# Small-head attention: heads in row groups of the array, exponentials over two banks, maxima over one

## The edit

Each head of a group gets a row group of its own, at partitions 0, 32, 64 and 96. The stacks are a quarter as large, and nothing is padded with zeros. A score product contracts 24 or 12 rows and a transposed product 26 or 14, where it was 96 and 128. The transposed scores now take four banks, and one exponential reads two banks, 1024 columns. The scores take two banks instead of four. The maxima are split before the transpose instead of after it, and ScalarE copies them out of PSUM. A group is loaded by eight DMAs instead of two. The stacks' memsets change with the layout. Ends of semaphore counts and their names are left out here.

```diff
@@ -295,7 +295,7 @@
 
 def small_head_stacks(g):
 
-    return (g.sb("q_stack", [P, 4, 4, T], F32R), g.sb("k_stack", [P, 4, 4, T], F32R),
+    return (g.sb("q_stack", [P, 4, T], F32R), g.sb("k_stack", [P, 4, T], F32R),
             g.sb("v_group", [P, 4, T // P, P], F32))
 
 
@@ -325,13 +325,9 @@
 
         @block.gpsimd
         def _(pool):
-            qs, ks, vg = stacks
-            nc.gpsimd.memset(ks[:].bitcast(F32), 0.0).then_inc(s["zeros"].sem, 1)
-            nc.gpsimd.memset(vg[:], 1.0).then_inc(s["zeros"].sem, 1)
-            nc.gpsimd.memset(qs[:, 2:4].bitcast(F32), 0.0).then_inc(s["zeros"].sem, 1)
-            pool.wait_ge(s["zeros"].sem, s["zeros"].at(3))
-
-            nc.gpsimd.memset(ks[MAX_ROW:MAX_ROW + 2].bitcast(F32), 1.0).then_inc(s["zeros"].sem, 1)
+            _, ks, vg = stacks
+            nc.gpsimd.memset(ks[:].bitcast(F32), 1.0).then_inc(s["ones"].sem, 1)
+            nc.gpsimd.memset(vg[:], 1.0).then_inc(s["ones"].sem, 1)
 
         @block.tensor
         def _(pe):
...
 
-
-            after(nc.vector.memset(stacks[0][:, 0:2].bitcast(F32), 0.0))
             if rope:
                 dve.wait_ge(s["dma"].sem, s["dma"].at(16))
...
     s = g.s
     heads = P // hd
     NG = B * heads // 4
     K1 = 3 * hd
+    K2 = K1 + 2
     KT = T // P
     TILES = 4 * KT
+    PAIRS = TILES // 2
     DIVIDE = 5 if differential else 2
     BODY = 4
-    q_scr = g.scratch["q"].rearrange("(e r) t -> e r t", r=K1)
-    k_scr = g.scratch["k"].rearrange("(e r) t -> e r t", r=K1)
+    LOADS = 16 * 8
+    ROWS = 16 * 2
+    q_scr, k_scr = g.scratch["q"], g.scratch["k"]
     HD_V = 8
     PAIR = 2 if differential else 1
     v_part, out_part = by_part(g.v_tok, heads // 16), by_part(g.att_tok, heads // 16)
     WIDTH = 4 // PAIR * HD_V
     qs, ks, vg = stacks
     with g.sb("probs", [P, KT, 4, T], F32) as probs, \
-         g.sb("neg_max", [P, 2, TILES], F32) as neg_max, \
-         g.sb("max_parts", [TILES, 2, 2, P], F32) as max_parts, \
+         g.sb("neg_max", [P, 2, 4, KT], F32) as neg_max, \
+         g.sb("max_parts", [P, 2, 2, TILES], F32) as max_parts, \
+         g.sb("max_rows", [2 * TILES, 2, P], F32) as max_rows, \
          g.sb("raw", [P, 2, T], F32) as raw, \
          g.sb("recip", [P, KT, 4], F32) as recip, \
          g.sb("second", [P, 2, KT, 2, HD_V], F32) as pair_t, \
-         g.pb("scores", [P, 4, T], F32) as sc_ps, \
-         g.pb("scoresT", [P, 2, T], F32) as st_ps, \
+         g.pb("scores", [P, 2, T], F32) as sc_ps, \
+         g.pb("scoresT", [P, 2, 2, T], F32) as st_ps, \
          g.pb("values", [P, T], F32) as o_ps, \
          g.pb("rawT", [P, KT, 4, 32], F32) as rt_ps, \
          nc.Block() as block:
-        mt_ps = rt_ps[:].rearrange("p t j r -> p (t j r)")[0:TILES, 0:P]
-        SPLIT = 5
+        mt_ps = rt_ps[:].rearrange("p t j r -> p (t j r)")[0:2 * TILES, 0:P]
+        TURN = 5
 
         def group(i, p, d=0):
...
@@ -477,23 +466,30 @@
                 for p in range(BODY):
                     step(i, p)
 
+        def tile(t):
+
+            return t // 4, (t + 2) % 4
+
         @block.sync
         def _(sp):
             def step(i, p):
                 if at := group(i, p, 3):
                     gi, gp, n = at
 
-                    sp.wait_ge(s["st"].sem, s["st"].at(TILES * (n - 3)))
+                    sp.wait_ge(s["st"].sem, s["st"].at(PAIRS * (n - 3)))
                     for dst, src in ((qs, q_scr), (ks, k_scr)):
-                        sp.dma_start(dst[0:K1, gp].bitcast(F32), src[bass.ds(n * 4, 4)].rearrange("e r t -> r e t")
-                                     ).then_inc(s[f"load{gp}"].sem, 16)
+                        for j in range(4):
+                            sp.dma_start(dst[32 * j:32 * j + K1, gp].bitcast(F32),
+                                         src[bass.ds(n * 4 * K1 + j * K1, K1)]).then_inc(s[f"load{gp}"].sem, 16)
                 if at := group(i, p, 1):
                     gi, gp, n = at
 
-                    sp.wait_ge(s["max_split"].sem, s["max_split"].at(n + 1))
+                    sp.wait_ge(s["max_rows"].sem, s["max_rows"].at(n + 1))
                     for r in range(2):
-                        sp.dma_start(qs[MAX_ROW + r:MAX_ROW + r + 1, gp].bitcast(F32)
-                                     .rearrange("o j (t q) -> o (j t) q", t=KT), max_parts[:, gp % 2, r]).then_inc(s[f"rows{gp % 2}"].sem, 16)
+                        sp.dma_start(qs[K1 + r:K1 + r + 97:32, gp].bitcast(F32)
+                                     .rearrange("j (t q) -> j t q", t=KT),
+                                     max_rows[r * TILES:(r + 1) * TILES, gp % 2]
+                                     ).then_inc(s[f"rows{gp % 2}"].sem, 16)
 
             steps(sp, step)
 
...
@@ -519,22 +515,28 @@
         def _(act):
             def step(i, p):
                 cur = group(i, p)
-                for t in range(TILES):
+                for u in range(PAIRS):
                     if cur:
                         _, _, n = cur
-                        kt, j = t // 4, t % 4
-                        act.wait_ge(s["st"].sem, s["st"].at(TILES * n + t + 1))
+                        kt, j = u // 2, 2 * (u % 2)
+                        act.wait_ge(s["st"].sem, s["st"].at(PAIRS * n + u + 1))
                         if j == 0:
 
                             act.wait_ge(s["pv"].sem, s["pv"].at(KT * (n - 1) + kt + 1))
-                        nc.scalar.activation(probs[:, kt, j], st_ps[:, t % 2], ACT.Exp, scale=scale
+                        nc.scalar.activation(probs[:, kt, j:j + 2], st_ps[:, u % 2], ACT.Exp, scale=scale
                                              ).then_inc(s["exp"].sem, 1)
-                    if t == 4 and (at := group(i, p, -1)):
+                    if u == 2 and (at := group(i, p, -1)):
                         gi, gp, n = at
                         act.wait_ge(s["pv"].sem, s["pv"].at(KT * (n + 1)))
                         act.wait_ge(s["rawT"].sem, s["rawT"].at(n - 1))
                         nc.scalar.activation(raw[:, gp % 2], o_ps[:], ACT.Identity,
                                              bias=g.den_eps(hd)).then_inc(s["raw"].sem, 1)
+                    if u == TURN // 2 + 1 and (at := group(i, p, 1)):
+                        gi, gp, n = at
+                        act.wait_ge(s["maxT"].sem, s["maxT"].at(n + 1))
+
+                        act.wait_ge(s[f"rows{gp % 2}"].sem, s[f"rows{gp % 2}"].at(gi * 2 * ROWS + ROWS * (gp // 2)))
+                        nc.scalar.activation(max_rows[:, gp % 2], mt_ps, ACT.Copy).then_inc(s["max_rows"].sem, 1)
 
             steps(act, step)
 
...
@@ -570,23 +572,26 @@
                 for t in range(TILES):
                     if ahead:
                         _, gp, n = ahead
+                        qt, j = tile(t)
                         dve.wait_ge(s["scores"].sem, s["scores"].at(TILES * n + t + 1))
                         if t == 0:
-                            dve.wait_ge(s["maxT"].sem, s["maxT"].at(n - 1))
-                        nc.vector.tensor_reduce(neg_max[:, gp % 2, t:t + 1], sc_ps[:, t % 4], X, ALU.max,
+                            dve.wait_ge(s["max_split"].sem, s["max_split"].at(n - 1))
+                        nc.vector.tensor_reduce(neg_max[:, gp % 2, j, qt:qt + 1], sc_ps[:, t % 2], X, ALU.max,
                                                 negate=True).then_inc(s["max"].sem, 1)
-                    if t == SPLIT and next_:
+                    if t == 0 and next_:
                         _, gp, n = next_
-                        dve.wait_ge(s["maxT"].sem, s["maxT"].at(n + 1))
-
-                        dve.wait_ge(s[f"rows{gp % 2}"].sem, s[f"rows{gp % 2}"].at(next_[0] * 64 + 32 * (gp // 2)))
-                        nc.vector.tensor_copy(max_parts[:, gp % 2, 0].bitcast(F32R), mt_ps
+                        dve.wait_ge(s["max"].sem, s["max"].at(TILES * (n + 1)))
+                        dve.wait_ge(s["maxT"].sem, s["maxT"].at(n - 1))
+                        nc.vector.tensor_copy(max_parts[:, gp % 2, 0].bitcast(F32R),
+                                              neg_max[:, gp % 2].rearrange("p j t -> p (j t)")
                                               ).then_inc(s["max_hi"].sem, 1)
-                    if t == SPLIT + 1 and next_:
+                    if t == 1 and next_:
                         _, gp, n = next_
                         dve.wait_ge(s["max_hi"].sem, s["max_hi"].at(n + 1))
-                        nc.vector.tensor_tensor(max_parts[:, gp % 2, 1], mt_ps, max_parts[:, gp % 2, 0],
-                                                ALU.subtract).then_inc(s["max_split"].sem, 1)
+                        nc.vector.tensor_tensor(max_parts[:, gp % 2, 1],
+                                                neg_max[:, gp % 2].rearrange("p j t -> p (j t)"),
+                                                max_parts[:, gp % 2, 0], ALU.subtract
+                                                ).then_inc(s["max_split"].sem, 1)
```

(52 more changed lines are left out.)

## The computation

```python
# block 0
s = jnp.einsum('bhtd,bhsd->bhts', q, k) / scale
m = jnp.max(s, axis=-1, keepdims=True)
e = jnp.exp(s - m)
num = jnp.einsum('bhts,bhsd->bhtd', e, v)
den = jnp.sum(e, axis=-1, keepdims=True) + EPS
out = (num / den)
...
# block 2
def attend(qh, kh):
    scores = jnp.einsum('bthd,bshd->bhts', qh, kh) * SCALE
    p = jax.nn.softmax(scores, axis=-1)
    return jnp.einsum('bhts,bshe->bthe', p, v12)
attn1 = attend(q1, k1)
attn2 = attend(q2, k2)
...
a = attn1 - lam * attn2
```

## Where the time went without the edit

| | before |
|---|---|
| median of 3 runs | 2286.44 us (2284.1 to 2289.15) |
| profiled execution, span | 2284.4 us |
| TensorE busy | 2015.5 us (88%) |
| VectorE busy | 1397.3 us (61%) |
| ScalarE busy | 1199.0 us (52%) |
| 1430 to 1600 us (block 2's loop): PE, DVE, ACT busy | 168.1, 136.0, 115.6 of 170 us, granted clock 1.00 |
| 75 to 90 us (block 0, first scores): PE, DVE, ACT busy | 15.0, 14.4, 0.0 of 15 us, granted clock 0.50 |

### One profiled run, no edit

The page is one execution under the profiler, slowest core; times in us unless marked ns, Lnnn a source line. Parts: engine busy times, 40 slices in busy tenths (PEclk is TensorE's granted clock), DMA queues, the critical chain, the costliest instruction groups (busy, mean ns, idle before and its releaser), DMA issues. The chain is left out here.

```text
span 2284.4 us, 34114 instructions
## 1 busy us (share of the span) xinstructions
PE 2015.5 (88%) x10034; PEld 1327.6 (58%) x10034; DVE 1397.3 (61%) x2608; ACT 1199.0 (52%) x2148; POOL 368.9 (16%) x346
## 2 busy tenths in 40 slices
PE   4699978998799999999898975999999967986897
PEld 3344436776688888887477742444444422643775
DVE  5677724765655555554167767878888832714676
ACT  3266666776433333333554451666666655345543
POOL 3000004432211111110033340000000000001333
PEclk8699998999899999998989985999999987987998
DMA  3311001210000000000022103000000000000220
GB/s 136 98 30 29 22 16 58 77 55 19 13 8 6 7 7 7 7 5 11 5 91 73 62 24 111 16 16 15 18 15 15 12 1 1 1 0 21 89 76 37
DMA packets 44533, 74.76 MB, mean 33 GB/s; under 512 B 8256, under 2 KB 26360, under 8 KB 40840
## 3 DMA queue, kind: packets, MB, share of 16 engines
q1 hardware_dynamic: 44448, 73.70, 10.5%
HBM read 58.78 MB, written 13.92 MB: 32 GB/s over the span
## 5 line engine op out<-in xcount | busy, mean ns | idle before, releaser
L530 ACT ACTIVATE probs<-scoresT 128x512 f32<-128x512 f32 x768 | 430.5, 598 | 302.9 <-PE scoresT L631 295.7
L576 DVE TENSOR_REDUCE neg_max<-scores 128x1 f32<-128x512 f32 x768 | 488.9, 683 | 146.5 <-PE scores L625 144.3
L625 PE MATMUL scores<-k_stack,q_stack 96*128 96x512 f32 x768 | 344.3, 463 | 56.3 <-DMA k_stack<-scratch_k 56.3
L1035 PE MATMUL up_ps<-h_parts,w_up_parts 128*128 128x512 f32 x1200 | 323.4, 423 | 39.6 <-POOL w_down_parts L1233 33.5
L631 PE MATMUL scoresT<-q_stack,k_stack 128*128 128x512 f32 x768 | 330.6, 434 | 5.3 <-ACT probs L530 5.2
L1035 PEld LDWEIGHTS up_ps<-h_parts,w_up_parts 128*128 128x128 f32 x1200 | 243.0, 205 | 105.7 <-issue 40.5
L625 PEld LDWEIGHTS scores<-k_stack,q_stack 96*128 96x128 f32 x768 | 152.6, 199 | 242.0 <-DVE neg_max L576 163.0
L1171 DVE TENSOR_TENSOR hidden_parts<-hidden,hidden_parts 128x512 fp32r<-128x512 f32 x232 | 192.2, 849 | 78.5 <-ACT hidden_parts L1092 73.9
L631 PEld LDWEIGHTS scoresT<-q_stack,k_stack 128*128 128x128 f32 x768 | 144.4, 189 | 118.5 <-ACT probs L530 106.9
L607 PE MATMUL values<-probs,v_group 128*32 128x512 f32 x1536 | 204.6, 604 | 8.2 <-ACT raw L536 4.3
L1043 PE MATMUL down_ps<-hidden_parts,w_down_parts 128*128 128x512 f32 x792 | 204.7, 400 | 3.8 <-DVE hidden_parts L1171 3.2
(11 more groups left out here) (239 smaller groups left out, 2797.8 us busy)
## 6 DMA issues: line engine op xcount, KB each, us to landing
weights_of<-scratch_comb SPq DMA_DIRECT2D x25, 1024.0 KB, 4.7
scratch_q<-hi SPq DMA_DIRECT2D x16, 256.0 KB
scratch_k<-hi SPq DMA_DIRECT2D x16, 256.0 KB
q_stack<-scratch_q SPq DMA_DIRECT2D x16, 192.0 KB
k_stack<-scratch_k SPq DMA_DIRECT2D x16, 192.0 KB
q_stack<-scratch_q SPq DMA_DIRECT2D x32, 96.0 KB
k_stack<-scratch_k SPq DMA_DIRECT2D x32, 96.0 KB
w_up<-in_L_w SPq DMA_DIRECT2D x18, 128.0 KB
```

What stands on the lines that cost most here:

```text
L530: nc.scalar.activation(probs[:, kt, j], st_ps[:, t % 2], ACT.Exp, scale=scale).then_inc(s["exp"].sem, 1)
L576: nc.vector.tensor_reduce(neg_max[:, gp % 2, t:t + 1], sc_ps[:, t % 4], X, ALU.max, negate=True).then_inc(s["max"].sem, 1)
L625: nc.tensor.matmul(sc_ps[:, t % 4], qs[r, gp, j, qt * P:(qt + 1) * P], ks[r, gp, j], start=True, stop=True).then_inc(s["scores"].sem, 1)
L1035: mm = nc.tensor.matmul(up_ps[:, n % 4], wup[:, q, w_part, k, t * P:(t + 1) * P], hp[:, h_part, cols(c)], start=w_part + h_part == 0, stop ...
```

## On the chip

The edit cost 11.7% of the run time.

The changed kernel takes 2553.49 us (median of 4 runs, 2547.44 to 2557.61) against 2285.27 us for the kernel before in the same series: ratio 1.1172, 95% interval 1.1151 to 1.1193. It is 268 us slower. The prediction was 2263 us.

What follows compares the result with a forecast made beforehand. The prediction took TensorE as nearly full in the steady loop, with VectorE close behind. Its terms, -22 +11 +5 -14 -3 = -23 us, gave 2263 us, range 2225 to 2310.

Steps and rivals of the forecast that it cites:

- The step that failed: Steady attention loop: durations such as values block 1.06 us and product to reduction 0.54 us were taken to hold after the change.
- main term: Steady attention loop: 0.5 us saved in each of 44 groups, about 22 us in all.
- Products side by side free TensorE: Attention loop: two or three 512-column products run together in different row groups, so TensorE stops being the limit.
- A group would take 13.5 us: Steady attention loop: a group of 16 tiles goes from 14.0 us to 13.5 us, following the two-bank chain.
- The way to a slower end is the ring of two score banks: Steady loop: two banks hide nothing, a group takes 15.0 us, +44 us, kernel near 2326 us; slower overall given 0.23.
- The smaller terms: Outside the steady groups: +11 us ahead-only groups, +5 us loads, -14 us memsets, -3 us drain.
- the first two groups of each layer: Ahead-only groups at the slow clock: a tile costs 0.79 instead of 0.62 us, plus 11 us.
- The memsets and the projections: Before the loop: GpSimd memsets that slow vector casts shrink or go, saving about 9 us in one layer, 5 in the other.
- the eight loads: Before the first group: eight small loads instead of two add about 5 us.
- The end of each loop: Drain of the attention loop: half as many exponentials, 3 us saved.

## Review

### Why the prediction was wrong

**The main cause, shown.** The kernel became 268 us slower because TensorE's granted clock fell from 1.00 to 0.50 in both attention loops, and it fell because the score and transposed products cover few of the array's 128 rows. With the order and the banks of the kernel before, and only the contraction cut from 96 and 128 rows to the 24 or 12 and 26 or 14 that carry data, the clock fell to 0.50 and the kernel took 2763.0 us instead of 2285.5 us. With the order and the banks of the change, and both products over all 128 rows, the clock was 1.00 and the kernel took 2294.5 us instead of 2553.5 us (that kernel sums four heads and computes another output; nothing in it runs side by side). The rows dropped from the padded layout held only zeros, yet they counted as work for the clock. The profile's busy time does not show the difference: 200.0 of 200 us at clock 0.50 in the first of these two runs, 188.3 of 200 us at clock 1.00 in the second.

**The step that failed.** The prediction took every duration of the steady loop from rows at clock 1.00 (values block 1.06 us, product to reduction 0.54 us) and never asked whether the change would keep that clock. Its main term, 0.5 us saved in each of 44 steady groups (22 us), rests on that. At half clock the two durations are 1.94 and 0.83 us, and a group takes 20.5 us in block 2 and 19.9 us in block 0 instead of 13.5 us. Against 13.9 and 13.8 us before, the 30 and 14 steady groups lose 30 × 6.6 + 14 × 6.1 = 283 us. The profile before held a hint that busy TensorE was no guarantee: with score products alone, 75 to 90 us, the engine was shown busy for all 15 us and the clock was 0.50. It did not point to rows, since the kernel with all 128 rows in both products had 0.50 in that stretch too. The Trainium skill, page "TensorE: Matmul & The Clock Gate", Part 1, "What's actually happening", says that the clock is set by how busy TensorE has recently been. By the busy time of the profile alone, that rule would have kept the cut kernel at full clock; the measurement disagrees.

**Products side by side free TensorE.** Half right. Three products of different row groups start within 0.01 us, so the array does run them together. But VectorE still waits for TensorE for 43.7 of 100 us in block 2 (18.8 us before): what side-by-side work saves in time is more than lost in the clock. It may still have a value at half clock, as far as two kernels that differ in more than this can show: the changed kernel needs 20.5 us a group, the one before with cut rows 24.1 us. The Trainium skill, same page, Part 3, "The mechanism", describes such overlap of row groups, and the trace agrees on it.

**A group would take 13.5 us.** Not reached in any run, and not tested as it stood: no run had side-by-side products at full clock in its steady loop. The sum behind it starts from 14.0 us where 115 reductions in 100 us give 13.9. With full rows and none side by side, the changed order took 14.1 us (block 0) and 14.6 us (block 2), against 13.8 and 13.9 us before.

**The way to a slower end is the ring of two score banks.** The cost is real, and its size was about right as far as the old order can show it: the prediction gave this case 15.0 us a group and 2326 us (its own terms add up to 2329). With the ring alone put into the kernel before, groups took 14.2 and 14.9 us and the kernel 2333.2 us, 48 us more (ratio 1.0211). It was named as the strongest way to lose, and the larger one was not named at all.

**The smaller terms.** In the first two groups of each layer, where only scores are computed, the clock is half before and after: forecast 0.79 us a tile, measured a pair of reductions every 1.57 us, right. The memsets and the projections: forecast 14 us saved and 5 us lost to the eight loads, net 9. Measured from the first memset to the first reduction, block 0 went from 41.9 to 32.5 us and block 2 from 49.3 to 40.8 us, together 18 us saved. So this term was too small by half. The end of each loop, forecast 3 us shorter in all, went from 28.6 to 23.6 us in block 0 and from 28.6 to 24.9 us in block 2 (from the start of the last reduction to the end of the last transposes), together 9 us saved. 283 - 18 + 11 for the score-only groups - 9 gives 267 us, near the measured 268 us.

**What stays open.** The runs do not give a rule for how rows, columns and idle time combine. With 128 rows in the transposed product and few in the score product the same loop ran at 0.50 and then at 1.00, 27.1 and 16.2 us a group, and nothing in the work changed where it turned over. In the order of the kernel before, cutting the rows of the score product alone was enough for 0.50 (3065.2 us). Sixteen added products of 128 rows a group did not lift the changed kernel's clock at all. Yet near the end of its block 2, where score products are over and only transposed products of 14 rows and values blocks are left, it had 1.00 from 2120 to 2125 us with TensorE busy for only 3.55 of 5 us. The values products cover all 128 rows; whether their larger share did this was not tested. Nor was it tested whether four row groups kept filled at once would hold the full clock.

### What to carry to other kernels

Before a contraction is cut to the rows that carry data, ask what the clock will do: at half clock a product of 12 rows lasted 0.79 us and one of 128 rows 0.80 us, so rows of zeros cost no time, and here they held TensorE at twice the speed. When a change alters the shape of the dominant matmuls, look at the granted clock first, and price every duration at both levels. Be wary of products over a few rows that alternate with products over all rows: here that cost 0.29 us a product. Grouping them is a way out that no run here tested.

### What the runs showed of the hardware that was not expected

- Full streaming does not keep the clock. With 12- and 14-row products started every 0.43 us and no idle time, the clock was 0.50; with 96 and 128 rows and zeros in most of them it was 1.00.
- Alternating 12 and 128 rows exposes the weight load. At half clock, products started 0.43 us apart with 12 and 14 rows in the same row group and 0.72 us apart where 12 and 128 rows alternated; the difference of 0.29 us is the length of one weight load. With 96 and 128 rows in turn, at full clock, products started 0.23 to 0.24 us apart and the load of 0.19 us stayed hidden. Where between 12 and 96 rows the cost begins was not tested. The Trainium skill, page "TensorE: Matmul & The Clock Gate", Part 3, "The mechanism", says in its list that a weight load overlaps a running product only where the row groups differ, and in the text above it that a load into the background weight buffer is pulled ahead too. In these traces loads overlapped where the row groups were the same, so the list's rule alone does not hold here.
- Two levels for one loop. With 128 rows in the transposed product and 24 or 12 in the score product, the clock was 0.50 until about 168 us in block 0 and then 1.00 to the end of that loop, and in block 2 0.50 from 1440 to about 1828 us and then 1.00, with the same instructions in each group.
- Casts on VectorE last longer beside memsets on GpSimd. A cast of 0.43 us took up to 6.51 us beside them before (47.27 us in block 0, beside a memset of 7.09 us; in block 2 up to 5.24 us). With the longest memset 1.81 us instead of 7.09 us, all but the first cast of block 0 took 0.42 to 0.43 us, and that one, beside a memset, 1.07 us.
